# Pairwise field products in a DLRM tower: half-embedding couples in pairs 8 to 11, added by VectorE

## The diff under test

In pairs 8 to 11 the first eight fields (pairs 0 to 3) are met by four half-embedding couples in one group of four rows, where four plain couples in two groups did it. The number of couples stays 128; groups go from 51 to 47. The two additions of each such group are done by VectorE (eight in all), one behind the first product that follows the group and one three products later. TensorE sums such a group from six couples behind its end on (`VECTOR_LAG`). Bursts have at most two groups, and one plain group alone goes when the group after it is a half-embedding group.

```diff
-QUAD_FROM = 12
+SOME_FROM, QUAD_FROM = 8, 12
...
-for _q in range(QUAD_FROM):
+for _q in range(SOME_FROM):
     _plain += [(_q, PAIR, _p, None) for _p in range(_q)] + [(_q, INSIDE, None, None)] * (_q % 2)
 for _i in range(0, len(_plain), 2):
     _group(_plain[_i:_i + 2], 2)
+for _q in range(SOME_FROM, QUAD_FROM):
+    _group([(_q, QUAD, _n, _half) for _half in range(2) for _n in range(2)], 4)
+    _plain = [(_q, PAIR, _p, None) for _p in range(4, _q)] + [(_q, INSIDE, None, None)] * (_q % 2)
+    for _i in range(0, len(_plain), 2):
+        _group(_plain[_i:_i + 2], 2)
...
+BY_VECTOR = [g for g in QUAD_GROUPS if COUPLES[GROUPS[g][0]][0] < QUAD_FROM]
+ADD_AFTER = {ends(g) + 3 * i: (g, i) for g in BY_VECTOR for i in range(2)}
...
-LAG, QUAD_LAG, BURST = 3, 10, 2
+LAG, VECTOR_LAG, QUAD_LAG, BURST = 3, 6, 10, 2
 BURST_AFTER = {}
+
+
+def _lag(g):
+    if g in BY_VECTOR:
+        return VECTOR_LAG
+    return QUAD_LAG if GROUPS[g][1] else LAG
+
+
 _next = 0
 for _k in range(NC):
     _ready = _next
-    while _ready < NG and ends(_ready) + (QUAD_LAG if GROUPS[_ready][1] else LAG) <= _k + 1:
+    while _ready < NG and ends(_ready) + _lag(_ready) <= _k + 1:
         _ready += 1
     _ready = min([_ready] + [g for g in range(_next + 1, NG) if GROUPS[g][2] != GROUPS[_next][2]])
-    if _ready - _next >= (1 if GROUPS[_next][1] else BURST) or _ready > _next and GROUPS[_ready - 1][3] + (
+    _ready = min(_ready, _next + BURST)
+    if _ready - _next >= (1 if GROUPS[_next][1] or GROUPS[min(_next + 1, NG - 1)][1] else BURST) or _ready > _next and GROUPS[_ready - 1][3] + (
             4 if GROUPS[_ready - 1][1] else 2) == CHUNK_ROWS:
...
         def wait_for_addition(engine, d):
-            engine.wait_ge(added, 2 * (d + 1))
+            if d < len(BY_VECTOR):
+                engine.wait_ge(added_by_vector, 2 * (d + 1))
+            else:
+                engine.wait_ge(added, 2 * (d - len(BY_VECTOR) + 1))
...
-            for g in QUAD_GROUPS:
+            for g in QUAD_GROUPS[len(BY_VECTOR):]:
                 for i in range(2):
...
                     ALU.mult).then_inc(prod_done, 1)
+                if k in ADD_AFTER:
+                    added_to, i = ADD_AFTER[k]
+                    first = GROUPS[added_to][0] + i
+                    dve.wait_ge(prod_done, first + 3)
+                    nc.vector.tensor_tensor(prod[:, home(first), :], prod[:, home(first), :],
+                                            half[:, home(first + 2), :], ALU.add).then_inc(added_by_vector, 1)
```

More of the change, by code:

```diff
@@ L240, in tower @@
         added = sem("added")
+        added_by_vector = sem("added_by_vector")
         summed = sem("summed")
```

## The program it belongs to

```python
e = stack([tbl_f[ids[:, f]] for f in range(32)], axis=1)      # 512 x 32 x 64
p, q = e[:, row], e[:, col]                                    # row, col = triu_indices(32, k=1)
z = einsum('bni,oni,bno->bn', p, kernel, q)                    # 512 x 496
h = concatenate([z, dense_ctx], axis=1)                        # 512 x 512
h = maximum(h @ W_top1 + b_top1, 0.0)
h = maximum(h @ W_top2 + b_top2, 0.0)
y = h @ W_top3
```

## Where the time went without the edit

| | |
|---|---|
| time, median of 3 | 239.25 us (239.09 to 240.2) |
| profiled execution | 239.14 us, span 237.3 us |
| TensorE matmul busy | 228.8 us (96%) |
| VectorE busy | 171.5 us (72%) |
| GpSimd busy | 170.9 us (72%) |
| granted TensorE clock | 1.0 |
| chain that ended last | TensorE 88%, VectorE 8% |

### Its profile

One profiled execution on the slowest core, in us unless ns is written; L12 is line 12 of the kernel. 1 busy time (PEld: TensorE's weight loads), 2 busy tenths in 40 slices (PEclk: granted clock), 3 DMA queues, 4 the chain that ended last, 5 costly groups with the idle time before them and its releaser, 6 DMA issues.

```text
span 237.3 us, 2851 instructions
## 1 busy us (share of the span) xinstructions
PE 228.8 (96%) x1138; PEld 80.1 (34%) x1138; DVE 171.5 (72%) x182; ACT 18.7 (8%) x31; POOL 170.9 (72%) x134
## 2 busy tenths in 40 slices
PE   7699999889889999999999999999999999999996
PEld 3233332333333333333333333332333333333341
DVE  2799429668676787878878878999999989930111
ACT  2500010000000000000000100000000000000121
POOL 4898777777777777777777777899959989950000
PEclk9999999999999999999999999999999999999999
DMA  2794224524315343514298322322210000000000
GB/s 50 181 261 143 77 50 125 169 50 116 96 25 125 110 113 90 143 28 114 37 373 183 102 44 88 110 67 90 48 43 0 0 3 0 0 0 3 0 0 0
DMA packets 10566, 19.32 MB, mean 81 GB/s; under 512 B 3646, under 2 KB 3902, under 8 KB 10425
## 3 DMA queue, kind: packets, MB, share of 16 engines
q1 hardware_dynamic: 7224, 15.72, 22.6%
q0 software_dynamic: 3328, 3.41, 8.2%
HBM read 15.45 MB, written 0.00 MB: 65 GB/s over the span
## 4 chain that ended last, share of the span: by engine, by line
PE 88%; DVE 8%; issue 2%; ACT 2%; DVEq 0%
PE t_ps L475 44%; PE z_ps L433 19%; PE tr_ps L419 7%; PE t_ps L490 4%; DVE prod L390 4%; PE t_ps L518 3%; PE z_ps L419 3%; DVE half L390 3%; PE tr_ps L408 3%; PE tr_ps L490 2%; PE tr_ps L453 2%; DVE e_quad L357 1%; ACT e_pair L325 1%; PE z_ps L525 1%; ACT prod L318 0%
## 5 line engine op out<-in xcount | busy, mean ns | idle before, releaser
L303 POOL DMA_INDIRECT rows<-table,idx x104 | 110.1, 1059 | 33.8 <-issue 31.4
L475 PE MATMUL t_ps<-e_pair,k_sb 64*128 64x512 f32 x512 | 122.6, 608 | 2.9 <-ACT e_pair L325 2.7
L390 DVE TENSOR_TENSOR prod<-t_ps,e_pair 128x1024 f32<-128x1024 f32 x76 | 88.6, 1218 | 31.4 <-PE t_ps L475 30.3
L475 PEld LDWEIGHTS t_ps<-e_pair,k_sb 64*128 64x128 f32 x512 | 45.1, 186 | 73.1 <-issue 41.3
L312 POOL TENSOR_TENSOR prod<-prod,half 128x1024 f32<-128x1024 f32 x26 | 60.6, 2370 | 5.9 <-DVE half L390 5.8
L433 PE MATMUL z_ps<-prod,const 128*32 128x512 f32 x408 | 50.0, 599 | 0.0
L390 DVE TENSOR_TENSOR half<-t_ps,e_quad 128x1024 f32<-128x1024 f32 x26 | 30.8, 1218 | 2.7 <-PE t_ps L475 2.3
L390 DVE TENSOR_TENSOR prod<-t_ps,e_quad 128x1024 f32<-128x1024 f32 x26 | 30.5, 1216 | 0.4 <-PE t_ps L475 0.4
L433 PEld LDWEIGHTS z_ps<-prod,const 128*32 128x32 f32 x408 | 10.2, 109 | 34.7 <-issue 25.3
L357 DVE TENSOR_SCALAR e_quad<-prod,row_numbers 125x512 f32<-125x512 f32 x48 | 19.4, 485 | 3.3 <-ACT prod L318 3.3
L325 ACT COPY e_pair<-tr_ps 128x512 f32<-128x512 f32 x14 | 8.2, 586 | 123.1 <-PE tr_ps L408 107.0
(11 more groups left out here) (30 smaller groups left out, 33.3 us busy)
## 6 DMA issues: line engine op xcount, KB each, us to landing
k_sb<-kernel_t SPq DMA_DIRECT2D x16, 512.0 KB, 3.9
e_quad<-e_pair SPq DMA_DIRECT2D x56, 64.0 KB, 2.0
rows<-table,idx POOLq DMA_INDIRECT x104, 2.5
half<-table SPq DMA_DIRECT2D x6, 250.0 KB
w_sb<-w SPq DMA_DIRECT2D x1, 1024.0 KB
w_sb<-w SPq DMA_DIRECT2D x1, 512.0 KB
dense_sb<-dense_t SPq DMA_DIRECT2D x1, 256.0 KB
const<-consts SPq DMA_DIRECT2D x1, 125.0 KB, 6.7
```

The costliest lines, as they stand in the source:

```text
L303: nc.gpsimd.indirect_dma_start(out=rows[:, i // 2, t, EMBED * (i % 2):EMBED * (i % 2 + 1)], out_offset=None, in_=tables[f], in_offset=bass ...
L390: nc.vector.tensor_tensor(ring[:, home(k)].rearrange("p (n b) -> p n b", n=2), t_ps[:, k % T_RING], meets, ALU.mult).then_inc(prod_done, 1)
L475: last = nc.tensor.matmul(t_ps[:, k % T_RING, bank, :], k_sb[side, k % (K_RING * K_GROUP), :], e_pair[side, pair, :], start=True, stop=True)
```

## Expected

The prediction had TensorE bound pairs 8 to 11 before and VectorE, at times starved, after the change. With 6 to 7 us more over these pairs and nothing given back, it forecast 245.3 us, range 241.0 to 248.0.

## Measured

The edit cost 2.4% of the run time.

| | before | changed |
|---|---|---|
| time, median of 4 | 239.53 us | 245.43 us (245.1 to 245.49) |
| ratio | | 1.024, 95% interval 1.021 to 1.027 |
| span of the profiled execution | 237.3 us | 243.6 us |
| TensorE matmul busy | 228.8 us | 228.0 us |
| VectorE busy | 171.5 us | 180.9 us |

The account below looks back on a forecast made before the run.

Parts of the forecast that it names:

- TensorE set the pace before, and the regrouping saves its time: Pairs 8 to 11: TensorE busy 10.00 us in each 10; four groups fewer take 3.7 us off it, all on the path.
- An addition of 1.15 us: VectorE, pairs 8 to 11: each of eight 128x1024 additions from SBUF estimated at 1.15 us, from the product's 1218 ns.
- case for the other side: Pairs 8 to 11: addition 0.97 us, VectorE never starved, 56.5 us against 57.5, time 238.2 us; chance of faster 0.06.
- VectorE's work alone is as long as the old stretch, so the pace passes to it: Pairs 8 to 11: VectorE has 57.9 us of work, TensorE 53.8, against an old stretch of 57.5 us.
- VectorE starved behind the bursts: Pairs 8 to 11: TensorE stops for each second addition; VectorE idles 0.6 us there, 0.9 us after the next burst.
- A period of ten couples: Pairs 8 to 11, stepped through: a pair of ten couples takes 16.1 us, where it took 13.7 plus 0.66.
- 6 to 7 us over the four pairs: Pairs 8 to 11: the longer pairs of ten couples add 6 to 7 us in all.
- Nothing given back later: From pair 12 on: VectorE busy 18.9 of 20 us at unchanged work, so none of the loss is recovered.

## Review

### Why the time went up as forecast, and which steps of the forecast were off

**Outcome and main cause.** The kernel went from 239.53 to 245.43 us; the forecast was 245.3 us. The cause is the place of the eight additions on VectorE and of TensorE's waits for them, not the amount of work. With the additions left out the kernel took 237.16 us. With all of them made, but TensorE not waiting for them at its bursts and leaving their results out, it took 240.86 us. With the complete computation and the additions two couples earlier, it took 241.44 us; with the bursts of these groups one couple earlier as well, 237.59 us, less than the 239.81 us of the kernel before in the same runs. Only the order differs between 237.59 and 245.43 us. That the forecast of 245.3 us came so close is partly luck: it had VectorE's work too long and its idle time too short.

**TensorE set the pace before, and the regrouping saves its time: right.** The forecast took 3.7 us off TensorE for four groups of sums fewer, from a stretch of pairs 8 to 11 of 57.5 us. From VectorE's first product of pair 8 to its first of pair 12, this stretch took 57.9 us before and 54.8 us with the additions left out, so 3.0 us arrived on the clock.

**An addition of 1.15 us: nearly right.** It measured 1.216 us from SBUF (1.214 to 1.219 in the four kernels that make it), the same as a product that reads PSUM. The Trainium skill, VectorE: DVE Perf Modes, section The TRN2 errata, has a formula for an fp32 `tensor_tensor` add, (N+151)/0.96 ns; for N = 1024 that is an estimate of 1224 ns, and the trace agrees within 1%. The forecast's case for the other side, an addition in 0.97 us by scaling a one-source comparison, falls with the same number.

**"VectorE's work alone is as long as the old stretch, so the pace passes to it": wrong.** The forecast charged a product with its length of 1.22 us and an addition with 1.15 us, and got 57.9 us. But instructions in a row on VectorE start every 1.13 us (the changed kernel has 120.26 to 121.39 us, and three products from there end at 124.87 us, with the next start at 124.78 us): the profile's lengths overlap by some 0.09 us. With 1.13 to 1.14 us from start to start, the 48 instructions need 48 x 1.135 = 54.5 us, an estimate, 3.4 us less than the old stretch. The complete kernel with the additions and bursts moved shows it: the same 48 instructions passed in 55.8 us. VectorE was not too full; in the changed kernel it stood idle 8.2 us in this stretch (0.87, 0.91, 0.83, 0.92, 1.04, 0.92, 1.05 and 1.62 us). With the additions left out it was idle 8.5 us, so, placed as they were, the additions filled almost none of that time.

**VectorE starved behind the bursts: right in kind, too small in size.** The forecast had TensorE stop for the second addition with two finished couples in hand, and VectorE idle 0.6 us behind that burst and 0.9 us behind the next. The trace has 1.13 us of waiting on TensorE, then 0.92 and 1.04 us of idle time on VectorE. A period of ten couples came out at 15.73 us, forecast at 16.1 us. The two errors, too much work and too little idle time, partly cancelled within it. As the instructions alone would have passed in 54.5 us, it is this idle time that made the stretch longer than before.

**6 to 7 us over the four pairs: somewhat large.** The stretch grew by 5.5 us (57.9 to 63.4 us). The sum by the runs: 3.0 us gained by the regrouping (additions left out); 4.1 us lost (54.8 to 59.0 us) by making the additions without waiting for them, which holds up the next products and so the three PSUM slots, 2.8 us of it seen as TensorE's waits for a slot; 4.4 us lost (59.0 to 63.4 us) by TensorE's waits at four bursts for the second addition, three of 1.1 to 1.2 us and one of 0.6 us.

**Nothing given back later: right.** From the first product of pair 12 to the end of the span 95.5 us passed before and 95.6 us with the change. The last 0.7 us between the profiled spans arose ahead of pair 8, where both kernels do the same work; the change does not explain that part, and the total of the forecast owes some of its closeness to it.

### What to carry to other kernels

Where two engines hand work back and forth over a few slots, a busy sum on either side doesn't tell whether extra work fits: ask at which instruction each engine will stop, how many finished pieces the other then holds, and how long the engine that restarts is away. Put a combining step soon behind the product that completes its operand (here directly behind it for the first of two additions, two products behind it for the second), and the consumer's in-order wait where the step has already ended; here moving both by one or two places was worth 7.8 us (245.43 to 237.59 us). Count an engine's capacity by the distance between starts of instructions in a row, not by their lengths.

### What the runs showed of the hardware

A VectorE instruction of 128x1024 that takes 1.22 us by its row let the next start 1.13 us behind its own start, also where one reads PSUM and the next reads SBUF alone. Directly behind the product that writes its operand, with a wait for that product, the addition started later: 1.24 to 1.25 us behind the product's start (111.21 to 112.45 us in the kernel with the additions and bursts moved). Such an addition thus starts 0.1 us later than one behind a product it doesn't need, and the order with it was still 4 us faster, with the additions alone moved.

The additions slowed some gathers on GpSimd. Between 84 and 142 us a gather took 944 ns on average before and 1016 ns in the changed kernel, where 5 of the 45 took 1.16 to 1.74 us. Each of the five began while an addition ran, as the second of these did (the addition ran from 109.05 to 110.27 us):

```profile
108.13 0.95 POOL L327 DMA_INDIRECT rows<-table,idx  x1 [0.30 <-issue]
109.38 1.70 POOL L327 DMA_INDIRECT rows<-table,idx  x1 [0.30 <-issue]
```

Three that began 0.1 us ahead of an addition, and three that began in the last 0.1 us of one, took 0.94 us. The gathers of the whole span don't show this (1059 ns on average before, 1040 ns after), since one gather in the first 10 us took 11.97 us before and 5.63 us after. In the stretch no instruction of TensorE or VectorE waited for a gather, and with the additions and bursts moved, gathers took 1062 ns there and the kernel was faster than before, so they are not the cause of the loss.
